# GpSimd's order in an attention group: query sums between the first pair's selects, and the second pair's first select ahead of the first pair's low part

## The diff under test

GpSimd's instructions in a group are put in another order; none is added, removed or resized. The first query sum goes between the first pair's selects of chunks 1 and 2, the second one behind its select of chunk 3, and the second pair's select of chunk 0 goes ahead of the first low part.

```diff
             def batch(b, with_next, first):
                 for g in range(G):
-                    for kc in range(TC):
-                        past(b, g, 0, kc)
+                    past(b, g, 0, 0)
+                    past(b, g, 0, 1)
                     if g + 2 < G:
-                        for which in range(2):
-                            q_sums(b, g + 2, which)
+                        q_sums(b, g + 2, 0)
+                    past(b, g, 0, 2)
+                    past(b, g, 0, 3)
+                    if g + 2 < G:
+                        q_sums(b, g + 2, 1)
+                    past(b, g, 1, 0)
                     if g + 1 < G:
                         q_low(b, g + 1, 0)
-                    for kc in range(TC):
+                    for kc in range(1, TC):
                         past(b, g, 1, kc)
                     if g + 1 < G:
                         q_low(b, g + 1, 1)
```

## What the kernel has to compute

```python
q = _rmsnorm(x @ wq_a.T, q_a_ln_w) @ wq_b.T          # 32 heads of 64 + 64 rotary
q_pe = _apply_rope(_deinterleave(q_pe), cos, sin)
scores = einsum('bqhd,bkhd->bhqk', q_full, k_full) * softmax_scale
attn = softmax(where(causal, scores, min), axis=-1)
out = einsum('bhqk,bkhd->bqhd', attn, v) @ wo.T
```

## Baseline

| | us |
|---|---|
| Median of 3 runs | 1146.9 (1145.01 to 1147.61) |
| Profiled execution, its own time | 1146.9 |
| Span of its trace | 1145.2 |
| TensorE matmul busy | 1041.5 (91%) |
| VectorE busy | 647.0 (56%) |
| ScalarE busy | 456.9 (40%) |
| GpSimd busy | 388.7 (34%) |

### Profiler output for the unedited kernel

The page is one execution under the profiler, slowest core; times in us unless marked ns, Lnnn a source line. Parts: engine busy times, 40 slices in busy tenths (PEclk is TensorE's granted clock), DMA queues, the critical chain, the costliest instruction groups (busy, mean ns, idle before and its releaser), DMA issues.

```text
span 1145.2 us, 18635 instructions
## 1 busy us (share of the span) xinstructions
PE 1041.5 (91%) x5894; PEld 695.7 (61%) x5894; DVE 647.0 (56%) x1921; ACT 456.9 (40%) x847; POOL 388.7 (34%) x436
## 2 busy tenths in 40 slices
PE   6737899999999999999999899999999999999897
PEld 1624556554777665665777565665777665664685
DVE  3734666773745566664736466664735566662522
ACT  0532545452331454552331455553322454551321
POOL 2002645530221555540211546451212555540101
PEclk9757999989999999999999999999999999999999
DMA  9942424330020422221020322221020422211000
GB/s 354 307 94 46 117 69 124 78 113 1 10 29 10 93 46 41 45 50 38 10 29 17 88 38 48 38 57 38 10 29 10 93 47 39 46 13 37 10 1 37
DMA packets 33018, 68.61 MB, mean 60 GB/s; under 512 B 4532, under 2 KB 7604, under 8 KB 31828
## 3 DMA queue, kind: packets, MB, share of 16 engines
q1 hardware_dynamic: 30616, 58.48, 22.0%
q10 hardware_dynamic: 2304, 8.91, 2.2%
HBM read 37.71 MB, written 4.24 MB: 37 GB/s over the span
## 4 chain that ended last, share of the span: by engine, by line
PE 48%; issue 12%; POOL 3%; ACT 2%; DMA 2%; DVE 2%; SPq 0%; POOLq 0%; ACTq 0%; DVEq 0%
PE ps L1196 7%; PE ps L1011 5%; PE ps L1035 5%; PE ps L1002 5%; PE ps L1043 5%; PE ps L1036 5%; PE ps L1037 5%; PE ps L1050 4%; PE ps L1220 4%; PE ps L1098 2%; DMA raw<-st 1%; POOL h_lo L708 1%; ACT pts L913 1%; POOL pts L837 1%; DMA qh<-mrow_sb 1%
## 5 line engine op out<-in xcount | busy, mean ns | idle before, releaser
L1273 DVE CUSTOM_DVE_ANT_0 ps<-ps,mask 128x512 f32<-128x512 f32 (+3 forms) x512 | 237.1, 522 | 144.1 <-PE ps L1011 138.0
L913 ACT ACTIVATE pts<-ps 128x512 f32<-128x512 f32 (+2 forms) x384 | 196.9, 524 | 120.3 <-PE ps L1037 112.7
L837 POOL TENSOR_SCALAR_AFFINE_SELECT pts<-pts 128x256 f32<-128x256 f32 x256 | 107.0, 434 | 273.9 <-ACT pts L913 273.5
L1035 PE MATMUL ps<-qh,k_hi 128*128 128x512 f32 (+2 forms) x384 | 175.4, 457 | 6.2 <-DMA qh<-mrow_sb 5.1
L828 POOL TENSOR_TENSOR ql<-raw,qh 96x1024 fp32r<-96x1024 f32 x64 | 152.6, 2387 | 36.0 <-ACT qh L900 36.0
L1036 PE MATMUL ps<-qh,k_lo 96*128 96x512 f32 (+2 forms) x384 | 139.4, 363 | 0.0
L1037 PE MATMUL ps<-ql,k_hi 96*128 96x512 f32 (+2 forms) x384 | 138.3, 360 | 0.0
L1011 PE MATMUL ps<-k_hi,qh 96*128 96x512 f32 (+3 forms) x512 | 119.1, 336 | 13.4 <-ACT qh L900 11.1
L1098 PE MATMUL ps<-g_sb,ut_sb 128*128 128x512 f32 x256 | 112.8, 594 | 2.6 <-DVE ut_sb L1291 2.6
L1011 PEld LDWEIGHTS ps<-k_hi,qh 96*128 96x128 f32 x512 | 86.9, 191 | 42.9 <-issue 25.3
L1002 PE MATMUL ps<-qnT,wq_sb 128*128 128x512 f32 x192 | 104.5, 634 | 8.8 <-PEq L456 5.5
(11 more groups left out here) (153 smaller groups left out, 1562.3 us busy)
## 6 DMA issues: line engine op xcount, KB each, us to landing
raw<-st SPq DMA_DIRECT2D x96, 256.0 KB, 4.2
wo_g<-wo ACTq DMA_DIRECT2D x8, 1024.0 KB, 4.7
x_sb<-x SPq DMA_DIRECT2D x4, 1024.0 KB, 5.4
x_res<-x SPq DMA_DIRECT2D x4, 1024.0 KB, 5.2
out<-ut_sb SPq DMA_DIRECT2D x16, 256.0 KB, 2.0
gate_raw<-wg SPq DMA_DIRECT2D x1, 2752.0 KB, 23.7
up_raw<-wu SPq DMA_DIRECT2D x1, 2752.0 KB, 13.6
down_raw<-wd SPq DMA_DIRECT2D x1, 2560.0 KB, 17.3
```

Source lines behind the costliest of these rows:

```text
L913: act.activation(p_of(kc, h0, nh), ps_of(kc, nh, i % 3), ACT.Exp, scale=SCALE).then_inc(e_done, 1)
L1035: pe.matmul(o, k_hi[:, k], qh[:, h0:h0 + nh, kc * P:], start=True, stop=False)
L1273: dve.tensor_tensor_reduce(ps[:, bank, off:off + n], ps[:, bank, off:off + n], mask[:, S - n:S], 1.0, NEG, ALU.add, ALU.max, mt[:, h * TC ...
```

## Measured

Faster: a run takes 0.61% less time than it did.

The changed kernel takes 1139.7 us (median of 4 runs, 1139.1 to 1140.13) against 1147.26 us (1145.01 to 1147.73) before: a ratio of 0.9939, with a 95% interval of 0.9923 to 0.9955. The forecast was 1137.

What follows compares the result with a forecast made beforehand. The prediction took TensorE to bound the kernel, its largest wait being for GpSimd's select at the row sums. Gains of 7 us in the later batches and 3 us in the first led to 1137 us, range 1131 to 1143.

Steps and rivals of the forecast that it cites:

- The wait moved: TensorE's row sums: the 1.02 us wait goes from chunk 0 to chunk 1, and the group gains 0.35 to 0.4 us.
- The group's gain: Each group in the batches after the first gains 0.37 us of the 1.02 us wait; 18 groups make 7 us.
- The first query sum's early start: On GpSimd, the first query sum can start at 444.67, when VectorE's third product is done, 0.6 us sooner.
- The prediction's strongest way to the other side: First sum holds GpSimd; chain slips 0.65 us, chunk 1 starts 0.2 us later in 24 groups: 1151.7 us; slower: chance 0.05.
- The first batch's 3 us: First batch's six waits, longer at about 8.7 us together, were put at a gain of 0.5 us each, 3 us.
- two terms too large: The gains claimed for the later batches' 18 groups, 7 us, and for the first batch's six groups, 3 us.

## Afterwards

### Why the direction was right and the gain a little smaller than forecast

**The wait moved, as forecast.** The prediction said that TensorE's wait of 1.02 us a group, for the second pair's first select, would go from chunk 0 to chunk 1 of the row sums and shrink. After the change key chunk 0 does not wait, chunk 1 waits 0.62 us, and the 24 waits sum to 17.8 us instead of 27.1. This is the main cause of the measured 7.6 us (1147.26 to 1139.7): the groups of the three later batches shortened from 19.12 (in the fourth batch 19.19) to 18.85 us, which is 18 groups and 5.3 us. With that one select put ahead of the low part and nothing else changed, the kernel took 1133.17 us, 12.8 us under the 1146.01 us of the kernel before in the same set of runs, and its groups are 10.9 us shorter in all.

**The group's gain was sized at 0.37 us and is 0.27 to 0.34.** The end of chunk 1's select was put 6.33 us behind the end of VectorE's product; it came 6.41 us behind (441.71 to 448.12), since the sum started 0.08 us after its product and not at once. And chunk 1 had started 0.05 us sooner before than was assumed: chunk 0's row sums take 0.86 us (1.71 less the 0.85 of chunk 1), so from 450.54 it was 451.40 and not 451.45. The mechanism stood; the term was too large, 7 us for 5.3.

**The first query sum's early start was not a gain.** The prediction counted the sum's start 0.6 us sooner as what shortens the chain. It starts 0.5 us sooner, but GpSimd idles 1.28 us for it, and two selects that ran in that gap before now stand behind it with 0.73 us. That the select of chunk 1 would then end later than before the change, at 451.0 instead of 450.86, was in the prediction's own numbers and was not read from them. With only the sums split, each group of the later batches is 0.23 us longer and the kernel slower (ratio 1.0021, 1.0007 to 1.0036). So in the later batches the change is a gain of about 0.5 us a group and a loss of about 0.2. The prediction's strongest way to the other side, a first sum that holds up GpSimd, was right in that the sum costs time (0.2 us a group), and wrong in its size: the chain behind the sum slipped by 0.08 us, not by 0.65.

**The first batch's 3 us did not come.** The prediction gave its six groups 0.5 us each, because it took their waits for longer, 8.7 us together by subtraction. They were 7.6 us together (1.17 to 1.55 each), and the fourth batch's were 1.2 us each too, so a longer wait was no reason for a larger gain. The groups gained 0.10 us in the mean (20.46 to 20.36), 0.6 us for six: 0.41 us in the first of the five measured and 0.02 in each of the others. That 0.41 belongs to the split of the sums: with only the select moved, this group is still 0.36 us longer than the next ones (20.43 against 20.07), with only the sums split it is not (20.62 against 20.63); why is open. In the first batch VectorE makes ternary weights in the middle of the group, and the select that chunk 1 waits for now falls among them. The first batch's timeline in the kernel after, L1305 and L1307 being the weights:

```profile
221.92 1.06 PE L1047 MATMUL ps<-pts,ones 128*32 128x512 f32 x8
...
223.06 0.62 DVE L1305 TENSOR_SCALAR below_p<-down_raw,bit 128x704 bf16<-128x704 f32 x1
...
223.72 0.97 DVE L1307 SCALAR_TENSOR_TENSOR down_w<-down_raw,bit,below_p 128x704 fp32r<-128x704 f32 x1
...
224.00 0.85 PE L1047 MATMUL ps<-pts,ones 128*32 128x384 f32 x8 [1.02 <-POOL pts L837]
```

and GpSimd's select in the same stretch:

```profile
223.26 0.69 POOL L837 TENSOR_SCALAR_AFFINE_SELECT pts<-pts 128x256 f32<-128x256 f32 x1
```

The select takes 0.69 us where the median is 0.41, and ends 0.27 us after VectorE's first weight instruction (223.68); the one behind it ends 0.27 us after the second (224.69, 224.96). Those 0.28 us are as much as a group of the later batches gained. The Trainium skill, "SBUF — State Buffer", section "SBUF: two separate sides", says that GpSimd and VectorE share one pair of ports, which is held exclusively for a whole instruction. The two ends fit that, for an instruction with two inputs in SBUF as L1307 is; that L1305 takes the lock too is argued from its end alone. With the select moved alone, the same select starts at 222.17, just ahead of VectorE's first weight instruction at 222.24, and takes 0.40 us; chunk 1 waits 0.46 us instead of 1.02, and the first batch gains 0.3 us a group. That agrees with the reading, without the ternary work itself having been moved.

**Nearly two microseconds came from elsewhere.** The groups give 5.9 us, the medians 7.6. In the traces before and after, the stretches outside the groups differ by TensorE's granted clock: in the first trace before, 3.4 us in the feed-forward part ran at 1.2 GHz, which cost 1.44 us, and a like stretch at 250 us lasted 6.8 us instead of 3.4 and cost 1.3; the start of the program, 1.23 us longer after, takes most of one of them back. A second trace of the unchanged kernel lacks the stretch at 358 us and has the short one at 250. But over many runs the clock differs with the order: the mean granted clock was 0.967 in 18 runs of the unchanged kernel, 0.970 in the four of the kernel after, and 0.970 in 12 with only the sums split, where the time rose by 2.85 us and the groups by 5.1. The forecast had no term for the clock, and so it was luck that the total came nearer to it than its parts did: two terms too large by 1.7 and 2.4 us, one missing of about 1.7. Why the new order runs at the higher mean clock is open.

### What to carry to other kernels

When several pieces of work stand in one engine's queue ahead of the result that another engine waits for, list everything in front of each awaited result: moving one result forward pays until the next one, and that one's place sets the gain. Work that waits for a late input must not be put ahead of work that is ready and used to fill that very gap. Try the two halves of a reordering apart: here one half alone was worth 12.8 us, and the whole 7.6. Compare two traces by the length of a repeated group as well as by the total: here 1.7 of the 7.6 us lay outside the groups.

### What was not expected of the hardware

A GpSimd select of 0.41 us took 0.69 and up to 1.05 us next to VectorE's weight instructions, although the two engines share no data there. And TensorE's granted clock fell to its lower level for some 3.4 us in the feed-forward part, behind a stretch in which it had idled (matmul busy for 1.21 of the 2.7 us from 356 to 358.7): in two of three traces of the unchanged kernel at 358 us, at about 1.4 us each time. In the third it had idled more (busy for 0.79 of the same 2.7 us), and the clock did not fall. The Trainium skill, "TensorE: Matmul & The Clock Gate", section "What's actually happening", describes the clock as throttled by default and released by activity. These traces agree in that idle time stands in front of the fall; the executions of one program show that as much idle time need not lead to it.
